# Sparse graph layer on one core: the d table is stored by SyncE, between the third and fourth wide load

## The edit

The stores of d go from ScalarE's queue to SyncE's, behind the third wide load; the wide loads begin only when the last full tiles of x have landed. `base` is made by iota and small matmuls instead of comparisons. The ids of the dense rows are spread by one matmul with a diagonal matrix, and the terms of those rows are made before the remaining list slots. The norms go by two groups in place of four. The order of lists, adds, weights and slots changes with this, and one more piece is gathered before the dense rows.

```diff
-    BEFORE_DENSE = WIDE + 2
+    BEFORE_DENSE = WIDE + 3
+    BEFORE_TABLE = 3
     GROUPS = [(4, 8), (8, 11), (1, 4), (0, 1)]
-    SUMMED = [WIDE + 1, WIDE + 1, HALF + 2, len(PIECES)]
+    SUMMED = [HALF + 2, HALF + 2, HALF + 2, len(PIECES)]
+    NORMS = [(1, TILES, 3), (0, 1, 5)]
...
 sync:
+            sp.wait_ge(x_in[BANKS - 1], 16)
             for v in range(WIDE):
+                if v == BEFORE_TABLE:
+                    for k in range(BANKS):
+                        a, b = k * TPB, min((k + 1) * TPB, TILES)
+                        sp.wait_ge(d_ready, k + 1)
+                        sp.dma_start(table[a * P:b * P, :]..., d_rows[:, a:b, :]).then_inc(table_out, 16)
...
 gpsimd:
-            (edges, step_up: iotas, a memset and 17 tensor_scalar)
+            pool.memset(base_row[:, :, :], 0.0).then_inc(base_cleared, 1)
+            for v in range(WIDE, V):
+                    ins = pool.iota(base_row[0:1, v - WIDE, ...], [[w, m], [0, R[v]]], base=col, ...)
+            ins.then_inc(base_in, 1)
...
 scalar, d_rows:
                 nc.scalar.copy(d_rows[:, a:b, :]..., aggp[:, a * P:b * P]).then_inc(d_ready, 1)
-                act.wait_ge(d_ready, k + 1)
-                act.dma_start(table[a * P:b * P, :]..., d_rows[:, a:b, :]).then_inc(table_out, 16)
...
 scalar, end:
+            slots(12, 13)
             act.wait_ge(table_out, 16 * BANKS)
             sums(0), sums(1), sums(2)
             update(0), update(1), update(2)
             slots(13, 14)
             act.preload_act_table(ACT.Sqrt)
-            root(0), root(1)
-            act.preload_act_table(ACT.Gelu)
-            update(2), slots(14, 15)
-            act.preload_act_table(ACT.Sqrt)
-            root(2), root(3)
-            act.preload_act_table(ACT.Gelu)
-            slots(15, 17)
-            act.preload_act_table(ACT.Sqrt)
-            root(4), root(5)
-            act.preload_act_table(ACT.Gelu)
-            slots(17, len(PIECES))
+            root(0, 0)
+            weights(WIDE + 6, len(PIECES))
+            root(0, 1)
+            act.preload_act_table(ACT.Gelu)
+            slots(14, len(PIECES))
             sums(3)
             update(3)
             act.preload_act_table(ACT.Sqrt)
-            root(6), root(7)
+            root(1, 0), root(1, 1)
...
 vector:
-            v.wait_ge(steps_in, SPLIT + 2)
-            v.tensor_reduce(base[:, :], step_up[:, :, :], AX.X, ALU.add).then_inc(base_ready, 1)
             largest(0)
             scan(0) ... scan(3)
+            adds(0, 1)
             scan(4)
             scan(5)
+            adds(1, 2)
             scan(6)
             flag_mids(0)
-            adds(0, 1)
             scan(7)
...
             centre(0)
+            centre(1)
             adds(13, 14)
+            centre(2), scaled(0), adds(14, 15), norms(0), adds(15, 16), normed(0)
+            adds(16, len(PIECES))
+            centre(3), scaled(1), norms(1), normed(1)
-            (before: norms(0), centre(1), norms(1), centre(2), norms(2), centre(3), norms(3) with adds between)
...
 tensor:
             def prepare(c):
                 (11 matmuls for the ids)
-                for t in range(TILES):
-                    ins = pe.matmul(small[:, 3 * P:3 * P + CHUNK], ids[:, t:t + 1].broadcast_to([P, P]), pick_row[:, t, :], ...)
+            def spread_ids(c):
+                pe.wait_ge(diag_ready, c * 2 + 2)
+                pe.matmul(small[:, 3 * P:3 * P + CHUNK], ones_row[:, :], id_diag[:, :], start=True, stop=True)
+            def row_terms(c):
+                (transpose of x_row and the two matmuls of sTh, before in the loop of heavy_rows)
```

More of the change, by code:

```diff
@@ L83, in layer @@
     PARTS_OF = {R[v]: M[v] for v in range(WIDE, V)}
-    MAX_M = max(M)
     STEPS = [[(sum(m for m, _ in spans[:n]), m, w) for n, (m, w) in enumerate(spans)] for spans in SPANS]
@@ L145, in layer @@
         ones32 = sb("ones32", [P, TILES], F32)
-        ones_row = sb("ones_row", [1, P], F32)
+        ones_row = sb("ones_row", [CHUNK, P], F32)
         zerob = sb("zerob", [1, BANK], BF16)
@@ L149, in layer @@
         fold_pad = sb("fold_pad", [P, len(SIZES), 2 * P + max(SIZES)], BF16)
-        step_up = sb("step_up", [P, SPLIT, MAX_M], F32)
         base = sb("base", [P, SPLIT], F32)
@@ L153, in layer @@
         repeatb = sb("repeatb", [P, SPLIT, P], BF16)
-        edges = sb("edges", [P, len(SIZES), MAX_M], F32)
         top_j = sb("top_j", [P, V * SLOTS], U32)
@@ L171, in layer @@
         w_pack = sb("w_pack", [P, sum((LAST - PK[c]) * (PACKS[c][3] - PACKS[c][2]) for c in (1, 2))], F32)
+        base_row = w_pack[0:1, 0:SPLIT * P].rearrange("p (v n) -> p v n", n=P)
         flat = adj_sb[:, :, :].rearrange("p t n -> p (t n)")
@@ L204, in layer @@
         sTh = sb("sTh", [P, CHUNK], F32)
+        id_diag = sb("id_diag", [CHUNK, CHUNK], F32)
         ix_all = sb("ix_all", [P, CHUNK + 2], I32)
@@ L256, in layer @@
         masks = sem("masks")
-        steps_in = sem("steps_in")
+        base_cleared = sem("base_cleared")
+        base_in = sem("base_in")
         nodes_in = sem("nodes_in")
@@ L309, in layer @@
         ids_ps = sem("ids_ps")
+        diag_ready = sem("diag_ready")
+        spread_ids_ps = sem("spread_ids_ps")
         sTh_ps = sem("sTh_ps")
@@ L349, in _ @@
             sp.dma_start(xt[0:TAIL, FULL, :], x[FULL * P:N, :]).then_inc(xtail_in, 16)
+            sp.wait_ge(x_in[BANKS - 1], 16)
             for v in range(WIDE):
+                if v == BEFORE_TABLE:
+                    for k in range(BANKS):
+                        a, b = k * TPB, min((k + 1) * TPB, TILES)
+                        sp.wait_ge(d_ready, k + 1)
+                        sp.dma_start(table[a * P:b * P, :].rearrange("(t p) d -> p t d", p=P),
+                                     d_rows[:, a:b, :]).then_inc(table_out, 16)
                 rows = min(P, N - R0[v])
@@ L376, in _ @@
             n_out = 0
-            for k, (a, b) in enumerate(GROUPS):
+            for k, (a, b, _) in enumerate(NORMS):
                 sp.wait_ge(out_ready, k + 1)
                 f = min(b, FULL)
[L380 to L383, removed]
+                sp.dma_start(out[a * P:f * P, :].rearrange("(t p) d -> p t d", p=P),
+                             y[:, a:f, :]).then_inc(stored, 16)
+                n_out += 1
                 if b > FULL:
@@ L402, in _ @@
             pool.wait_ge(adj1_pad, 2)
[L403 to L409, removed]
-            for v in range(WIDE, V):
[L411 to L417, removed]
+            pool.memset(base_row[:, :, :], 0.0).then_inc(base_cleared, 1)
+            pool.wait_ge(base_cleared, 1)
+            for v in range(WIDE, V):
+                col = 0
+                for first, m, w in STEPS[v]:
+                    ins = pool.iota(base_row[0:1, v - WIDE, first * R[v]:(first + m) * R[v]
+                                             ].rearrange("p (b r) -> p b r", r=R[v]), [[w, m], [0, R[v]]],
+                                    base=col, channel_multiplier=0, allow_small_or_imprecise_dtypes=True)
+                    col += m * w
+            ins.then_inc(base_in, 1)
             pool.memset(fold_pad[:, :, :], 0.0).then_inc(fold_padded, 1)
@@ L485, in _ @@
                                aggp[:, a * P:b * P]).then_inc(d_ready, 1)
-                act.wait_ge(d_ready, k + 1)
-                act.dma_start(table[a * P:b * P, :].rearrange("(t p) d -> p t d", p=P),
-                              d_rows[:, a:b, :]).then_inc(table_out, 16)
             act.preload_act_table(ACT.Gelu)
@@ L583, in update, with root @@
                                      ACT.Gelu).then_inc(act_done, 1)
-            def root(n):
-                a, b = GROUPS[n // 2]
-                act.wait_ge(var_ready, n + 1)
+            def root(j, n):
+                a, b, first = NORMS[j]
+                act.wait_ge(var_ready, first + n)
                 nc.scalar.activation(sd[:, a:b], mv[:, a:b, 1], ACT.Sqrt, bias=eps[:, 0:1]).then_inc(sd_ready, 1)
             s_copy(0)
-            signs(0, 1)
+            signs(0, 2)
             s_copy(1)
-            signs(1, 2)
+            signs(2, 3)
             dT_copy()
-            signs(2, 3)
             s_copy(2)
@@ L600, in _ @@
             s_copy(4)
+            slots(0, 1)
             signs(5, REST)
-            slots(0, 1)
+            slots(1, 2)
             signs(REST, REST + 1)
             weights(0, 2)
+            slots(2, 3)
             signs(REST + 1, WIDE)
-            slots(1, 2)
-            weights(2, 4)
+            weights(2, 5)
             pack_rows(0)
             signs(WIDE, WIDE + 1)
-            weights(4, 5)
+            slots(3, 4)
             signs(WIDE + 1, HALF)
             weights(5, REST)
-            signs(HALF, HALF + 1)
@@ L614, in _ @@
[L614 to L618, removed]
+            slots(4, 5)
+            signs(HALF, HALF + 2)
+            pack_rows(1)
+            signs(HALF + 2, HALF + 4)
+            signs(HALF + 4, V)
+            slots(5, 6)
             weights(REST, WIDE)
```

(161 more changed lines are left out.)

## What the kernel has to compute

```python
s = x @ msg_w[:, :D].T
d = x @ msg_w[:, D:].T
messages = gelu(s[:, None, :] + d[None, :, :] + msg_b)      # exact gelu
aggregated = einsum('ijd,ij->id', messages, adj)
new = concatenate([x, aggregated], -1) @ upd_w.T + upd_b
h = gelu(new) + x
h = layernorm(h) * ln_w + ln_b
out = layernorm(x + h)                                      # over the last axis, eps 1e-5
```

## Where the time went without the edit

| | before |
|---|---|
| time, median of 3 (range) | 186.04 us (184.74 to 187.03) |
| profiled execution, its own time | 186.83 us |
| profiled execution, span | 185.0 us |
| mean granted TensorE clock (share of full) | 0.641 |
| busy: TensorE matmul | 99.1 us (54%) |
| busy: VectorE | 104.1 us (56%) |
| busy: ScalarE | 81.7 us (44%) |
| busy: GpSimd | 90.3 us (49%) |
| moved by DMA | 16.08 MB, mean 87 GB/s |

### One profiled run, no edit

One profiled execution on the slowest core, in us unless ns is written; L12 is line 12 of the kernel. 1 busy time (PEld: TensorE's weight loads), 2 busy tenths in 40 slices (PEclk: granted clock), 3 DMA queues, 4 the chain that ended last, 5 costly groups with the idle time before them and its releaser, 6 DMA issues.

```text
span 185.0 us, 1819 instructions
## 1 busy us (share of the span) xinstructions
PE 99.1 (54%) x455; PEld 78.1 (42%) x455; DVE 104.1 (56%) x310; ACT 81.7 (44%) x184; POOL 90.3 (49%) x116
## 2 busy tenths in 40 slices
PE   0799790039284002729986679805977230233560
PEld 0785570015183002717985676502664230222540
DVE  7519999962999699566090600045025077585423
ACT  2249764301559802912529730051152943535531
POOL 8899000277787878787457778787820000000000
PEclk9999965555559755755556957955557655555555
DMA  5999951134311212122109322111210001000100
GB/s 162 295 421 414 311 156 58 43 112 92 78 57 43 57 43 56 43 59 58 44 4 253 120 59 57 54 45 43 57 30 2 4 0 57 0 28 0 43 0 22
DMA packets 11214, 16.08 MB, mean 87 GB/s; under 512 B 3284, under 2 KB 8570, under 8 KB 11204
## 3 DMA queue, kind: packets, MB, share of 16 engines
q1 hardware_dynamic: 6468, 8.69, 13.8%
q0 software_dynamic: 2624, 6.13, 12.2%
q10 hardware_dynamic: 2112, 1.15, 2.4%
HBM read 14.55 MB, written 1.41 MB: 86 GB/s over the span
## 4 chain that ended last, share of the span: by engine, by line
DVE 25%; PE 25%; ACT 21%; DMA 18%; issue 7%; POOL 2%; ACTq 1%; SPq 1%; DVEq 1%
DMA d_table<-d_rows 12%; PE aggp L1235 9%; ACT adj_sb L533 3%; DMA xt<-in_x_dram 3%; DMA g<-d_table,top_j 3%; PE aggp L1251 3%; PE aggp L1216 3%; DVE top_j L751 3%; PE small L1189 3%; DVE g L857 3%; ACT g L540 2%; ACT w_split L533 2%; DVE pick L812 2%; ACT scratch L496 2%; DVE stats L921 2%
## 5 line engine op out<-in xcount | busy, mean ns | idle before, releaser
L446 POOL DMA_INDIRECT g<-d_table,top_j x62 | 61.1, 985 | 36.2 <-issue 18.3
L540 ACT ACTIVATE g<-g 128x512 f32<-128x512 f32 (+1 forms) x20 | 11.4, 583 | 47.1 <-DVE g L857 47.1
L1235 PE MATMUL aggp<-w_split,g 128*128 128x64 f32 (+4 forms) x52 | 11.3, 368 | 19.2 <-ACT g L540 19.2
L1235 PE MATMUL aggp<-adj_sb,g 128*128 128x128 f32 (+2 forms) x84 | 17.8, 371 | 7.0 <-ACT g L540 7.0
L1235 PEld LDWEIGHTS aggp<-w_split,g 128*128 128x128 f32 x52 | 11.0, 308 | 19.9 <-ACT g L540 19.7
L1235 PEld LDWEIGHTS aggp<-adj_sb,g 128*128 128x128 f32 x84 | 14.0, 241 | 9.9 <-ACT g L540 7.6
L496 ACT ACTIVATE scratch<-adj_sb 128x1356 bf16<-128x1356 f32 x9 | 12.0, 1334 | 6.0 <-DVE adj_sb L743 6.0
L745 DVE MAX8 pay<-adj_sb 128x8 f32<-128x1356 f32 x9 | 14.2, 1574 | 0.3
L751 DVE FIND_INDEX8 top_j<-pay,adj_sb 128x8 uint32<-128x1356 f32 x9 | 14.1, 1565 | 0.0
L857 DVE TENSOR_TENSOR g<-g,pay 128x512 f32<-128x512 f32 (+1 forms) x17 | 10.6, 638 | 5.6 <-DMA g<-d_table,top_j 5.0
L533 ACT ACTIVATE adj_sb<-ident,pay 128x128 f32<-128x128 f32 x36 | 11.0, 386 | 1.9 <-DVE pay L799 1.9
(11 more groups left out here) (185 smaller groups left out, 241.0 us busy)
## 6 DMA issues: line engine op xcount, KB each, us to landing
adj_sb<-in_adj_dram SPq DMA_DIRECT2D x8, 677.0 KB, 12.6
g<-d_table,top_j POOLq DMA_INDIRECT x62, 2.7
xt<-in_x_dram SPq DMA_DIRECT2D x2, 256.0 KB, 3.7
d_table<-d_rows ACTq DMA_DIRECT2D x2, 256.0 KB, 12.8
adj_sb<-in_adj_dram SPq DMA_DIRECT2D x1, 391.4 KB
out_dram<-y SPq DMA_DIRECT2D x1, 256.0 KB
adj<-in_adj_dram SPq DMA_DIRECT2D x1, 253.5 KB, 21.4
adj<-in_adj_dram SPq DMA_DIRECT2D x1, 246.5 KB, 18.9
```

The source lines that it names most:

```text
L446: pool.indirect_dma_start(g[:, FIRST_SLOT[p] + k, :], None, table, bass.IndirectOffsetOnAxis(ix[:, lo + k:lo + k + 1], 0)).then_inc(g_in[u ...
L540: nc.scalar.activation(gs, gs, ACT.Gelu).then_inc(gelu_done, 1)
L1235: ins = pe.matmul(aggp[:, a:b], g[:, FIRST_SLOT[p] + k, :], w_of(p, k)[:, a - lo:b - lo], start=False, stop=(k == COUNT[p] - 1), skip_grou ...
```

## A guess before measuring

The prediction took the start to be bound by the table's transfer, its stores slowed beside the wide loads. Start and scans 9, middle 6, end 8: 186 - 9 - 6 - 8 = 163 us, range 154 to 173.

## Measured

New time over old: 0.841, so faster.

The changed kernel takes 156.75 us (median of 4 runs, 155.34 to 158.25) against 185.57 us: a ratio of 0.841, 95% interval 0.832 to 0.851. It is faster, by 28.8 us.

The account below looks back on a forecast made before the run.

Parts of the forecast that it names:

- the first term: Start and scans: no 4.99 us wait for the first gather, fewer later waits, earlier scans; 8 to 10 us, summed as 9.
- The middle: Before the dense rows: 11 matmuls holding VectorE go, 4 us, and row terms move ahead, about 2 us more.
- The late table: Start: stores of d behind only three loads, table lands at 16 to 20 us, gathers begin 16 to 20 us earlier.
- the scans can begin 1 to 2 us before 13.33: VectorE's start: scans begin 1 to 2 us earlier, unless the later start of the loads eats it.
- The lead of the gathers: GpSimd: not all of the earlier gathers reaches the end, since VectorE's scans fill most of 13 to 77 us.
- about 2 us more for the row terms moved ahead: Middle: making the dense rows' terms earlier gains about 2 us, besides 4 us for the 11 matmuls.
- The end: Tail: two of four norm groups go, with two table loads at 1.3 and two rounds of waits at about 3; 8 us.
- the last 4.65 us of matmuls stay: Tail: TensorE's final 4.65 us of matmuls and the last norm remain as before.
- The other side: Loads held until d is ready delay scans; a ten-tile norm group starts after the dense rows: 188 us; slower by over 2%: 0.03.

## Review

### Why the prediction was right, and where its terms were off

The forecast was 163 us, from three terms: 9 us at the start and in the scans, 6 in the middle, 8 at the end. The measured time is 156.75 us, with the direction right; the terms came out at 4.1, 14.8 and 12.7 us of the span. That the sum missed by only 6 us is in part luck: the first term was 5 us too large, the other two 9 and 5 us too small. By experiment the gain has three parts, none of which carries it alone.

**The main cause.** The kernel lost waits in three places one behind the other. The new end, with two norm groups in place of four, is worth 11.9 us by itself (185.78 to 173.85 us) and 9 to 10 us in the changed kernel, which took 165.92 us at its fastest with the old end. The middle, the new order of work and the new preparation of the dense rows, is worth about 15 us: with the stores and the end changed but the middle left as it was, the kernel took 0.925 of the time before, with the middle 0.841. The larger piece of it is the preparation of the dense rows: undone alone, the kernel took 164.49 us in place of 156.75 (0.898 of the time before in place of 0.841, about 10.6 us). With the rest of the middle undone as well it took 169.58 us on the same chip, 5.1 us more. The moved stores are worth 2 to 3.4 us by themselves (182.33 us), and 12.8 us (14 by the ratios) once the rest stands: with the stores put back alone, the changed kernel took 169.5 us. They are a condition for the new order more than a gain.

**The late table.** The forecast said that the transfer of the table bounds the start, because it shares the transfer engines with the wide loads, and that gathers would begin 16 to 20 us earlier. The cause was right, and the table was complete at about 17 us, within the forecast 16 to 20. The step from there to the gathers failed: they began at 21.1 in place of 35.6 us, 14.5 us earlier (15.6 with the stores moved alone), because the first gather then waits for the first indices, which VectorE had at 20.24 us. The forecast took the landing of the table for the start of the gathers.

The time to landing fell from 22.07 to 5.1 us for the slowest piece. What held the stores is seen before from 16 to 22 us, where both queues have work all the time (q1 is SyncE's with the loads, q10 ScalarE's with the stores; then packets, MB, share of the 16 transfer engines):

```profile
q1 hardware_dynamic: 479, 1.94, 90.1%
q10 hardware_dynamic: 478, 0.24, 14.9%
```

As many packets of each, but eight times the bytes for the loads: the two queues took turns packet by packet, store packets of 512 B against load packets of up to 5416 B. The Trainium skill, page "DMA: Bandwidth & Descriptors", section "Queues, rings and completion order", states that each transfer engine goes round its queue rows and drains a packet from one before it switches. The trace agrees by those counts; a packet of that page holds several descriptors, and from 28 to 32 us the trace shows the turns one by one, 34 packets of 5416 B and 36 of 512 B.

The last 8 us of the wait have a narrower cause. The three stores report with 48 completion signals, and 44 of them had come by 27.5 us; the last four came at 30.6, 31.1, 34.8 and 35.3, with the transfer engines busy for only 0.1 to 0.2. Four late signals, two for each of two stores, fit two of the 16 still taking turns with the loads. About 73 packets of 5416 B start after 24 us, and one wide load has 74 rows, so it is most likely that load, spread over two transfer engines only; no run tests it. Behind three loads of one queue, the stores no longer take turns with six more.

**The scans: mis-sized.** The term "8 to 10 us" for the start and the scans measured 4.1 us. The step that failed is the gain from "the scans can begin 1 to 2 us before 13.33". They did begin 2.7 us before, at 10.65, but that first `tensor_tensor` lasted 4.65 us in place of 0.29, until 15.30, while GpSimd made `xb` from 11.71 to 15.14. The early start of the scans was lost to it, and the first indices came at 20.24 us in place of 19.11. The rest is as the forecast said: the wait for the first gather fell from 4.99 to 1.34 us, and a wait of 1.74 us for ScalarE between the scans went.

**The lead of the gathers.** The forecast took no more than 9 us of it, since the scans fill VectorE. That was right and still too kind to the stores: moved alone, they made GpSimd stand 16.15 us at the dense rows, as its stream is in order and the row ids hang on the scans.

**The middle: mis-sized.** The term "4 us, and about 2 us more for the row terms moved ahead" was 6 us, but the middle gave 14.8: 7.5 from the scans to the row ids, and 7.3 from there to the end of the dense products. Undoing the dense preparation alone moved the row ids from 81.1 to 85.6 us (4.5 us, the forecast's 4), but the end of the dense products from 113.3 to 120.2, 6.9 us. The 2 us for the row terms left out that TensorE then has no idle time before the dense products (0.30 us in place of 6.62) and runs them in 2.60 us in place of 5.03, at the higher granted clock. The rest of the middle is the order of adds, weights and slots, the one piece more that is gathered before the dense rows, and the other way to make `base`: together 5.1 us by the times (169.58 against 164.49 us on one chip); no run takes these apart.

**The end: mis-sized.** The forecast named two table loads at 1.3 us and two rounds of waits at 3 us, 8 us in all; it was 12.7 us, and 11.0 with the new end alone (52.8 to 41.8 us). The step "the last 4.65 us of matmuls stay" failed, and the other way: as more of the last pieces now wait behind one large norm group, TensorE ends on 38 matmuls in 8.49 us, where it ended on 20 in 4.65. The end won 12.7 us in spite of these 3.8 us. With these taken back, the two groups that went were worth 8 us each, where the forecast took 4.3, one load and its waits. On the chain before it was 9.5 us from the first table load of one group to that of the next (156.97 to 166.50), though part of that is work that stays. Of the seven loads of a function table in the end, three are left, where the forecast's two fewer would have left five. The chain that ended last, after:

```profile
132.68 2.04 DVE stats L912 x10
...
135.55 0.30 ACT sd L590
135.88 1.28 ACT L648
137.17 0.53 ACT g L542
137.74 8.49 PE aggp L1243 x38
```

From the end of the dense products on, VectorE is busy 22.16 of 40.1 us, where it was 24.07 of 52.8: the work stayed, the round trips between VectorE and ScalarE went.

**The other side.** The strongest way to a slower kernel was that scans wait for the loads behind the stores, and that one large norm group takes back what the gathers win, 188 us. Neither came: in the changed kernel's profile no scan waited for a load behind the stores (with the stores moved alone one did, for 2.28 us, and in the changed kernel with the old end one, for 1.20), and the large norm group gave more than it took.

**What stays open.** Whether later loads should wait for the stores to land was not tried, nor the kernel without the wait for x; and the 5 us of the middle beside the dense preparation are known only as one sum. That the last 8 us of the old wait for the table came from one load on two transfer engines is read from the packets, not tested.

### What to carry to other kernels

A small transfer that others wait for goes ahead of the bulk loads on their own queue, not on a second queue beside them: beside them it got one turn in two of tiny packets and needed 22 us in place of 5. But an engine that can start 15 us earlier wins only what the next fixed place in its stream lets through: look in the trace for the instruction that it will then wait at, and shorten the way to that one in the same change. Short rounds between two engines in a tail are worth batching even if the last stretch of a third engine grows by it.

### What the runs showed of the hardware

**VectorE held by GpSimd.** In the changed kernel a `tensor_tensor` of VectorE on 128 x 128 took 4.65 us while GpSimd ran its own, and with the stores put back the second one took 2.85 in place of 0.28:

```profile
11.71 3.44 POOL L428 TENSOR_TENSOR xb<-xt,lnb_bc 128x512 f32<-128x512 f32 x3
12.46 2.85 DVE L724 TENSOR_TENSOR adj_sb<-adj_sb,not_ident 128x128 f32<-128x128 f32 x1
```

Both ended at about 15.3 us, just behind GpSimd's 15.14, as did the second one in the other two kernels with the new start (2.94 and 3.34 us). The `max` at 10.97 us with the stores put back, with one input, took its usual 1.57 us; its last 0.8 us ran beside GpSimd's first `tensor_tensor`. In the kernel before the loss was smaller: GpSimd's three ran from 14.54 to 18.06, and the VectorE one that began at 15.15 took 0.81 us and ended at 15.96, just after the second of the three had begun (15.76). The Trainium skill, page "SBUF — State Buffer", section "SBUF: two separate sides", calls the port pair of the two engines exclusive, the loser being fully blocked, and counts VectorE operations with two SBUF inputs among those that need it. The trace agrees that VectorE was held, for 2.85 us; how long differs, since VectorE came in behind one of GpSimd's instructions in the kernel before and only behind the last of three in the changed one. It doesn't show why the one of 4.65 us, which began at 10.65, was not done before GpSimd's reads began at 11.43, as it was in the other kernel within 0.29 us from 10.64.

**The clock at the dense products.** The same six matmuls took 2.60 us in the three profiled kernels where TensorE had list slots up to them (the changed one, the one with the stores put back, the one with the old end), and 5.02 to 5.03 us in the five where it had stood for 6.6 to 6.7 us just before. In the kernel before, the granted clock was at its upper level (2.4 GHz) while TensorE was busy ahead of that gap, fell in it, and stayed at the lower (1.2 GHz) behind it; the stretches show TensorE's busy time first, and the clock as the share of full ahead of the DMA share:

```profile
115.00:120.00 5.00, 4.34 (x21) 2.79 (x19) 0.00 (x0) 0.37 (x2) 3.78 (x5) 1.00 0.18 52
120.00:125.00 5.00, 0.00 (x0) 0.00 (x0) 2.35 (x3) 2.74 (x2) 4.08 (x4) 0.54 0.19 52
125.00:130.00 5.00, 3.21 (x5) 1.40 (x6) 2.32 (x6) 0.63 (x1) 3.78 (x5) 0.50 0.15 44
```

In the changed kernel it was 0.90 from 97.8 to 113.3 us, the products included. Filling the gap gave 2.4 us back without any work being taken away.
